# Cross-attention and FFN on one core: operand rows copied inside SBUF, and the attention's small VectorE steps on GpSimd

## The edit

For groups 0 to 5 the store to DRAM and the six loads are replaced by `copy_parts`: twelve DMAs per group, each from one part in `qkp` (128 partitions of 1 KB) to one set of 16 operand rows of 8 KB. A group's copies are issued part by part, high, middle and low, as the parts come out: three of each high part, two of each middle part, one of each low part. Whoever waited for the store before a part buffer is overwritten waits for the copies. Groups 6 and 7 keep the way through DRAM.

In the attention, VectorE's `split` of the maxima and its `residual` move to GpSimd (the splits of pairs 0 and 1 and the last pair's residual excepted). GpSimd can't take the residual from `mbank`, which is in PSUM, so ScalarE copies it to `ctxT` first (`projected`). GpSimd's own work (`xbo`, the ternary weights, the taps) is interleaved with these in a fixed order. `turn_max` on TensorE and `maxima` on ScalarE come one unit later than before.

```diff
--- before.py
+++ after.py
@@ -40,7 +40,9 @@
     NSETS = NG // 2
     ROUNDS = NSEL // 8
     SEL = 1 + 2 * ROUNDS
-    PROD = 16 * 6
+
+    DIRECT = NG - 2
+    PROD = [16 * 12] * DIRECT + [16 * 6] * (NG - DIRECT)
     CHUNKS = 4
     UNUSED = 96 + 320
     FIRST = {(5, 1): 0, (5, 2): 2, (6, 0): 4, (6, 1): 6, (6, 2): 8, (7, 0): 10, (7, 1): 12, (7, 2): 14}
@@ -164,7 +166,7 @@
             stat_step var_ok rstd_ok xn_ok xT_ps cT_ps xT_sb cT_sb q_ps k_ps v_ps qhi_ok khi_ok
             q_less1 k_less1 q_less2 k_less2 qmid_ok kmid_ok qlo_ok klo_ok
             n_ps sq_ok top_step maskT_ok negm_ok m_ps mask_ok v_sb xbo_ok
-            s_done max_ok t_done exp_ok pv_unit cU_ok nat_ps att_step ctxn_ok cT2_ps cT2_sb proj_ps x1_ok
+            s_done max_ok t_done exp_ok pv_unit cU_ok nat_ps att_step ctxn_ok cT2_ps cT2_sb proj_ps proj_sb x1_ok
             nm_hi nm_lo nm_ps nm_ok
             stat3 var3 rstd3 f_step xq_ok xqT_ps xqT_sb y_ps z_ok zmax_ok zsc_ok zr_ok zq_ok zt_ps
             zi_ok o_ps o_ok out_st l_step lsc_ok l_ps l_ok flags_ok seed_ok const_t""".split()
@@ -248,6 +250,17 @@
                 sp.dma_start(scr[g].rearrange("f a h n -> (f a) (h n)").rearrange("r (p t) -> p r t", t=GT),
                              qkp[g][:, :, :, :].rearrange("p f a t -> p (f a) t")).then_inc(part_st[g], 16)
 
+            def copy_parts(g):
+
+                sp.wait_ge(S["clear_ok"], 2 * CHUNKS * (g + 1))
+                for a, q_ok, k_ok in ((0, "qhi_ok", "khi_ok"), (1, "qmid_ok", "kmid_ok"), (2, "qlo_ok", "klo_ok")):
+                    sp.wait_ge(S[q_ok], g + 1)
+                    for s in ((0, 4, 1), (5, 6), (2,))[a]:
+                        sp.dma_start(op_most[s:128:ROWS, g, 1, :, :], qkp[g][:, 1, a, :]).then_inc(prod_in[g], 16)
+                    sp.wait_ge(S[k_ok], g + 1)
+                    for s in ((1, 5, 2), (4, 6), (0,))[a]:
+                        sp.dma_start(op_most[s:128:ROWS, g, 0, :, :], qkp[g][:, 0, a, :]).then_inc(prod_in[g], 16)
+
             def load_products(g, first=0, last=6):
 
                 sp.wait_ge(part_st[g], 16)
@@ -272,16 +285,15 @@
                                  op_last[HI_ROW:128:64, 0, :, :].rearrange("p k t -> p (k t)")).then_inc(ones_in[(g0 + 2) // 4], 16)
 
             for g in range(NG):
-                if g > 0:
+                if g > DIRECT:
                     store_parts(g - 1)
                 if g + 2 < NG:
                     sp.wait_ge(S["cT_ps"], g + 1)
                     load_ctx(g + 2)
                 if g in (1, 2):
                     load_x(sp, 2 * g + 2, 2)
-
-                if g > 1:
-                    load_products(g - 2)
+                if 0 < g <= DIRECT:
+                    copy_parts(g - 1)
                 if g == 3:
                     ones_rows(0, 2)
                 if g == NG - 1:
@@ -330,7 +342,7 @@
                     if g == NG - 2:
                         pool.wait_ge(S["wp_ok"], 4)
                         for early in (2, 3):
-                            pool.wait_ge(part_st[early], 16)
+                            pool.wait_ge(prod_in[early], PROD[early])
                     if op is kop and g == NG - 1:
                         pool.wait_ge(S["cT_ps"], NG)
                         pool.wait_ge(S["q_ps"], NG)
@@ -373,12 +385,24 @@
             pool.wait_ge(S["xn_ok"], NG)
             mask_rows(NSETS - 2)
             pool.wait_ge(S["bo_in"], 32)
-            for g in range(NG):
-                xbo(g)
             projections_over(pool)
-            pool.wait_ge(S["t_done"], UNITS)
-            pool.wait_ge(S["w_step"], 5)
-            pool.wait_ge(S["cw_in"], 32)
+            def split(p):
+
+                pool.wait_ge(S["max_ok"], 8 * (p + 1))
+                pool.wait_ge(S["nm_ps"], p - 1)
+                pool.wait_ge(S["nm_lo"], p)
+                whole = negmax[p % 2][:, :, :].rearrange("p b (f k) -> p b f k", f=2)
+                pool.tensor_copy(nmb[p % 2][:, :, :, 0, :], whole).then_inc(S["nm_hi"], 1)
+                pool.wait_ge(S["nm_hi"], p + 1)
+                pool.tensor_tensor(nmb[p % 2][:, :, :, 1, :], whole, nmb[p % 2][:, :, :, 0, :], ALU.subtract)\
+                    .then_inc(S["nm_lo"], 1)
+
+            def residual(p):
+                pool.wait_ge(S["proj_sb"], p + 1)
+                pool.wait_ge(S["xbo_ok"], p // 2 + 1)
+                xb = x_all[:, p * 2 * D:(p + 1) * 2 * D]
+                pool.tensor_tensor(xb, ctxT[:, :], xb, ALU.add).then_inc(S["x1_ok"], 1)
+
             tstep = [0]
 
             def chain(ins):
@@ -387,17 +411,51 @@
                 pool.wait_ge(S["t_step"], tstep[0])
 
             w1f = w1_n[:, :, :].rearrange("p c d -> p (c d)")
-            for wf, k in ((w1f, 0), (w2_n[:, :], 1)):
+
+            def ternary(wf, k):
                 chain(pool.tensor_scalar(wtmp[:, :], wf, wsc[:, k:k + 1], ROUND, ALU.mult, ALU.add))
                 chain(pool.tensor_scalar(wtmp[:, :], wtmp[:, :], ROUND, 1.0, ALU.subtract, ALU.min))
                 chain(pool.tensor_scalar(wf, wtmp[:, :], -1.0, None, ALU.max))
 
-            chain(pool.tensor_scalar(w1f, w1f, winv[:, 0:1], None, ALU.mult))
-            for c in range(CT):
+            def taps(c):
                 for k in range(TAPS):
                     pool.tensor_scalar(wtap[:, c, k, :], w1_n[:, c, :], cw[:, c, k:k + 1], None, ALU.mult)\
                         .then_inc(S["wtap_ok"], 1)
+
+
+            for g in range(NG // 2):
+                xbo(g)
+            split(2)
+            for g in range(NG // 2, NG):
+                xbo(g)
+            for p in range(3, 7):
+                split(p)
+                residual(p - 3)
+            pool.wait_ge(S["t_done"], UNITS)
+            pool.wait_ge(S["w_step"], 5)
+            pool.wait_ge(S["cw_in"], 32)
+            ternary(w1f, 0)
+            split(7)
+            residual(4)
+            ternary(w2_n[:, :], 1)
+            split(8)
+            residual(5)
+            chain(pool.tensor_scalar(w1f, w1f, winv[:, 0:1], None, ALU.mult))
+            taps(0)
+            split(9)
+            residual(6)
             mask_rows(NSETS - 1)
+            taps(1)
+            split(10)
+            residual(7)
+            taps(2)
+            split(11)
+            residual(8)
+            taps(3)
+            for p in range(12, NP):
+                split(p)
+                residual(p - 3)
+            residual(NP - 3)
 
             for g in range(3):
                 inv_std(S["var3"], S["rstd3"], g + 1)
@@ -441,7 +499,9 @@
                 else:
                     act.wait_ge(S["b_in"], 16 * 4)
                 if g >= 4:
-                    act.wait_ge(part_st[g - 4 if g < 6 else g - 2], 16)
+
+                    old = g - 4 if g < 6 else g - 2
+                    act.wait_ge(prod_in[old], PROD[old])
                 act.wait_ge(S["q_ps"], g + 1)
                 act.activation(qkp[g][:, 1, 0, :], psQ[:, :], ACT.Identity, bias=bq_c[:, 0:1]).then_inc(S["qhi_ok"], 1)
                 act.wait_ge(S["n_ps"], g)
@@ -476,7 +536,14 @@
             def turned(p):
                 act.wait_ge(S["cT2_ps"], p + 1)
                 act.wait_ge(S["proj_ps"], p)
+                if p < NP - 1:
+                    act.wait_ge(S["x1_ok"], p)
                 act.activation(ctxT[:, :], mbank[:, 0:2 * T], ACT.Copy).then_inc(S["cT2_sb"], 1)
+
+            def projected(p):
+
+                act.wait_ge(S["proj_ps"], p + 1)
+                act.activation(ctxT[:, :], mbank[:, 0:2 * D], ACT.Copy).then_inc(S["proj_sb"], 1)
 
             def weights(i):
                 act.wait_ge(S["wtr_ps"], i + 1)
@@ -490,10 +557,12 @@
                         exponentials(t, n)
                         if n % 4 == 0 and beta >= 1:
                             context(beta - 1)
+                        if n % 8 == 1 and beta >= 4:
+                            projected(beta // 2 - 2)
                         if n % 8 == 5 and beta >= 3:
                             turned(beta // 2 - 1)
                     p = 2 * s + n // 8 - 1
-                    if n % 8 == 2 and 2 <= p < NP:
+                    if n % 8 == 3 and 2 <= p < NP:
                         maxima(p)
                     if t == NG - 1 and n in (0, 1, 4, 5):
                         weights((0, 1, 4, 5).index(n))
@@ -761,7 +830,9 @@
                                   ALU.mult).then_inc(S["ctxn_ok"], 1)
 
             def residual(p):
+
                 dve.wait_ge(S["proj_ps"], p + 1)
+                dve.wait_ge(S["x1_ok"], p)
                 dve.wait_ge(S["xbo_ok"], p // 2 + 1)
                 xb = x_all[:, p * 2 * D:(p + 1) * 2 * D]
                 dve.tensor_tensor(xb, mbank[:, 0:2 * D], xb, ALU.add).then_inc(S["x1_ok"], 1)
@@ -775,13 +846,11 @@
                         weigh(p - 1)
                     if n % 8 == 3 and bt >= 2:
                         weigh_rden(p - 1)
-                    ps = 2 * s + n // 8 - 1
-                    if n % 8 == 0 and 2 <= ps < NP:
-                        split(ps)
```

(19 more changed lines are left out.)

## The program it belongs to

```python
x = x + xattn(layernorm(x), ctx, ctx, Wq, bq, Wk, bk, Wv, bv, Wo, bo)
x = x + ffn(layernorm(x), w1, conv_w, conv_b, w2)

def xattn(queries, keys, values, ...):          # 16 heads of 8, all in f32
    q, k, v = (split_heads(a @ W + b) for ...)  # [32, 16, 128, 8]
    q_norm = norm(q, axis=-1)
    _, idx = top_k(q_norm, 64)                  # half of the 128 tokens, per head
    scores = einsum('bhud,bhwd->bhuw', q[idx], k[idx]) / sqrt(8)
    context = einsum('bhuw,bhwd->bhud', softmax(scores), v[idx])
    return zeros.at[idx].set(context) @ Wo + bo

def ffn(x, w1, conv_w, conv_b, w2):             # 128 -> 512 -> 128
    h = bit_linear(x, w1)                       # activations on a grid of 8 bits, weights ternary
    h = silu(depthwise_conv1d(h, conv_w, conv_b))   # 3 taps along the tokens
    return bit_linear(h, w2)
```

## Where the time went without the edit

| | |
|---|---|
| median of 3 runs | 317.95 us (317.13 to 322.63) |
| profiled execution | 319.88 us, span 318.1 us |
| busy in the span | TensorE 88%, VectorE 80%, ScalarE 68%, GpSimd 26% |
| projections | to about 82 us; attention to about 195 us; then the FFN |
| mean granted clock | 0.962 |

### One profiled run, no edit

How to read it: one execution, slowest core, us unless ns; L and a number is a source line. 1 busy time by engine, 2 the same in 40 slices (tenths; PEclk the granted TensorE clock), 3 DMA queues, 4 the chain that set the end, 5 groups by cost and what they waited for, 6 DMA issues and landing times.

```text
span 318.1 us, 8289 instructions
## 1 busy us (share of the span) xinstructions
PE 278.4 (88%) x2996; PEld 163.3 (51%) x3002; DVE 252.9 (80%) x822; ACT 217.7 (68%) x407; POOL 83.6 (26%) x132
## 2 busy tenths in 40 slices
PE   0999877685869899899999999889899999999994
PEld 0655544353545556556666656544455555555552
DVE  7367767777879999999899986737989889885566
ACT  1588865344537687787778878638768769678674
POOL 7557864331292000994000001101101101100000
PEclk9999997879689999999999999999999999999997
DMA  6659999999404454000000000000010100101102
GB/s 168 108 162 284 267 261 300 302 340 356 140 4 101 104 142 105 4 4 8 6 6 4 4 4 5 3 0 0 2 33 1 35 10 23 33 1 34 35 0 66
DMA packets 25275, 27.57 MB, mean 87 GB/s; under 512 B 2566, under 2 KB 23430, under 8 KB 23686
## 3 DMA queue, kind: packets, MB, share of 16 engines
q1 hardware_dynamic: 24438, 26.95, 30.4%
q0 software_dynamic: 512, 0.13, 0.3%
q10 hardware_dynamic: 288, 0.00, 0.0%
HBM read 18.16 MB, written 8.39 MB: 83 GB/s over the span
## 4 chain that ended last, share of the span: by engine, by line
PE 52%; DVE 28%; issue 6%; DMA 5%; ACT 5%; SPq 4%; POOL 0%; DVEq 0%; another core or an unknown queue 0%
PE bank L1261 22%; DVE negmax L681 12%; PE bank L1043 6%; PE bank L1150 6%; PE bank L1007 5%; DMA op_most<-op_most 3%; SPq L259 3%; PE bank L1271 2%; DVE ctxn L759 2%; DMA scr<-qkp 2%; PE bank L1281 2%; PE bank L1181 2%; DVE work L643 1%; DVE xn L628 1%; DVE zmax L832 1%
## 5 line engine op out<-in xcount | busy, mean ns | idle before, releaser
L681 DVE TENSOR_REDUCE negmax<-bank 128x4 f32<-128x512 f32 x128 | 83.2, 683 | 15.4 <-PE bank L1043 14.6
L469 ACT ACTIVATE probs<-bank 128x512 f32<-128x512 f32 x128 | 74.1, 596 | 28.2 <-PE bank L1137 26.5
L1261 PE MATMUL bank<-w1t,xqT 128*128 128x512 f32 x192 | 88.4, 599 | 1.3 <-ACT bank L517 1.3
L1261 PEld LDWEIGHTS bank<-w1t,xqT 128*128 128x128 f32 x192 | 34.2, 190 | 33.8 <-issue 32.0
L357 POOL TENSOR_TENSOR rstd<-vare,minus_half 128x4 f32<-128x4 f32 x16 | 16.8, 1048 | 127.6 <-DVE vare L624 127.3
L1150 PE MATMUL bank<-probs,v_all 128*18 128x128 f32 x1024 | 44.5, 282 | 2.3 <-ACT probs L469 1.3
L1043 PE MATMUL bank<-op_most 64*128 64x128 bf16 x448 | 41.7, 226 | 5.2 <-DVE negmax L681 3.5
L1137 PE MATMUL bank<-op_most 64*128 64x128 bf16 x448 | 43.1, 224 | 0.0
L1043 PEld LDWEIGHTS bank<-op_most 64*128 64x128 bf16 x448 | 25.1, 97 | 24.2 <-DVE negmax L681 13.3
L339 POOL MEMSET op_most<- 128x512 f32 x56 | 26.5, 524 | 11.6 <-DVE xn L628 11.5
L556 ACT ACTIVATE z<-z,zsc 128x512 f32<-128x512 f32 x28 | 18.6, 710 | 15.9 <-DVE zsc L842 15.9
(11 more groups left out here) (136 smaller groups left out, 451.6 us busy)
## 6 DMA issues: line engine op xcount, KB each, us to landing
op_most<-scr SPq DMA_DIRECT2D x42, 256.0 KB, 8.6
scr<-qkp SPq DMA_DIRECT2D x6, 768.0 KB, 6.0
ctx_sb<-in_ctx_dram SPq DMA_DIRECT2D x8, 256.0 KB, 6.0
out_dram<-osb SPq DMA_DIRECT2D x7, 256.0 KB, 2.3
x_all<-in_x_dram SPq DMA_DIRECT2D x3, 512.0 KB, 8.0
scr<-op_most SPq DMA_DIRECT2D x2, 768.0 KB, 10.9
op_last<-scr SPq DMA_DIRECT2D x6, 256.0 KB, 4.6
x_all<-in_x_dram SPq DMA_DIRECT2D x2, 256.0 KB, 3.1
```

What stands on the lines that cost most here:

```text
L469: act.activation(probs[N % PRING][:, :], tbank[n % TRING][:, :], ACT.Exp, scale=SCALE).then_inc(S["exp_ok"], 1)
L681: dve.tensor_reduce(negmax[N // 8 % 2][:, b % 2, h0:h0 + 7:2], sbank[N % SRING][:, :].rearrange("p (h k) -> p h k", h=4), AX.X, ALU.max, n ...
L1261: last = pe.matmul(ybank[b][:, :], xqT[u][:, b, tap:tap + T], w1t[:, tap, :], start=False, stop=(tap == TAPS - 1), skip_group_check=True)
```

## Expected

Full DMA engines and SyncE's issuing were to bound the projection stage, TensorE the attention once VectorE was relieved. Terms: 317.95 + 0 (projections) - 3.5 (attention) + 1.5 (GpSimd's first split), about 316 us, range 306 to 324.

## On the chip

Change in run time: +3.9%.

The changed kernel takes 330.46 us (median of 4 runs, 330.22 to 331.35), the kernel before 318.89 us beside it. The ratio is 1.0387 with a 95% interval of 1.0326 to 1.0448: slower by about 12 us. The prediction was 316 us, in a range of 306 to 324.

A forecast was written before the change was run, and what follows sets the result against it.

The forecast's parts named there:

- The split of pair 2: Early attention, GpSimd: four residual preparations, half of 9.84 us, must run before its first split, costing some 1.5 us.
- The projection stage: Before the attention: no store and DRAM trip, but twelve small copies per group; 7 us won to 6 lost, likely even.
- The steady attention: Attention pairs: VectorE loses 0.8 us per pair, TensorE is then the limit; at most 4% of some 90 us, 3.5 us.
- The way to the other side: Projection stage: copies take over 0.8 us each, groups 6 and 7 wait, attention starts 8 us late; 326 us.

## Afterwards

### Why the prediction was wrong

The prediction came to 316 us, 2 us under the kernel before, and gave slower by over 2% one chance in five. Measured were 330.46 us against 318.89 of the kernel before, about 12 us more (ratio 1.0387). The main cause is a term that its sum did not have: at the end of the attention, the first 1/sqrt(variance) of the FFN stood on GpSimd behind a residual that waits 7.48 us for a later projection. VectorE and then TensorE stood still behind it. With that one instruction moved ahead of the residual, and all else of the change kept, the kernel took 323.43 us and the ratio fell from 1.0387 to 1.009.

- **What else GpSimd owes (missing).** The prediction looked at GpSimd once, for the split of pair 2. It treated the residual (adding the attention's result to x) as work that leaves VectorE and priced it by its duration. It did not ask who later needs GpSimd. The FFN's first 1/sqrt(variance), `rstd`, did, in the middle of the last group of the attention: before, GpSimd was idle and answered 0.1 us after the variance; after, the answer started 9.4 us after it. VectorE waited 8.54 us, TensorE behind it 6.33 us, and the way from pair 13 to the FFN's first convolution grew from 15.88 to 24.16 us. With the instruction moved it is 16.29 us. The Trainium skill says in "PSUM — Partial Sum Buffer", section Engine vs sequencer instructions, that the queues of ScalarE, VectorE and GpSimd are "strict FIFO"; the traces agree, since `rstd` had its input from 193.2 us on and started only when the residual ahead of it was done, at 202.60 us.
- **The split of pair 2 (right mechanism, mis-sized).** The split of the maxima stood on GpSimd behind four additions of the output bias, and the prediction put that at 1.5 us. Its own rows gave more: additions from 87.69 us on that take half of 9.84 us end at 92.6, against a split at about 89 before, so 3.6 us. In the changed kernel TensorE waited 2.64 us for the split, VectorE behind it 3.75 us, and TensorE's granted clock was 0.55 to 0.60 in the 8 us around and after it (96 to 104 us). With the split put ahead of all eight additions as well, the clock was 1.00 there and the kernel took 318.83 us instead of 323.43; the ratio fell from 1.009 to 0.9955, about 4.3 us. So the mechanism was seen, and the term was too small by some 3 us. It also depends on when the bias comes: with the copies undone and the same order on GpSimd, VectorE waited 0.90 us there, in the one execution that was profiled.
- **The projection stage (called most likely even, with a loss of up to 6 us).** In the changed kernel the attention started 3.75 us later. The copies alone, put into the kernel before, took 322.26 us, ratio 1.0074 (1.0031 to 1.0116), 2.4 us, and their attention started 1.3 us later in the one execution that was profiled; what makes it 3.75 us with both parts of the change stays open. The arithmetic behind the term held: the 72 copies, with six other transfers among them, lasted from 17.52 to 70.34 us, near the 70 us predicted, and ScalarE's buffer for group 6 came free at 66.76 us where 64 was given. The step that failed was to call this even: a buffer free at 66.76 instead of 60.21 us is a loss, and an earlier start of the copies had nothing to win, since ScalarE waited for no DMA before group 6 in the kernel before either, and the operands of group 0 are first read in group 5. With half of the bytes in each copy ScalarE's wait was 9.88 us against 10.66, so the bytes set little of it.
- **The steady attention (right, half the size).** VectorE lost the three steps per pair, 0.8 us by their durations; as neighbouring instructions overlap a little, its busy time per pair fell by 0.5 us, from 6.48 to 5.94. TensorE was the busiest engine before and after, 19.22 and 19.38 of 20 us, and a pair went from 7.12 to 7.01 us. Over twelve pairs 1.9 us came back (88.09 against 86.15 us), where the ceiling of 3.5 had been put in the sum as if it were the forecast. ScalarE bore its copy of 0.378 us.
- **The way to the other side** that the prediction named, small copies that take more than 0.8 us each, is not what happened: they took 0.62 us each to issue where the queue was not held up, 0.66 on average.

The rival explanation, that the residual became slow because it goes through a copy on ScalarE and an addition of 0.729 us on GpSimd instead of one of 0.416 us on VectorE, is ruled out as the main cause: that way is unchanged in the run that takes the ratio to 1.009. That the copies are the main cause is ruled out twice, by 1.0074 for the copies alone and by 1.0205 (1.0128 to 1.0283) for the attention's part alone. The two add up to 2.8%, against 3.9% for the full change. Their intervals allow that much, so whether one part makes the other dearer stays open. The traces have one candidate, the wait behind the split of pair 2: VectorE's is 3.75 us with both parts and 0.90 with the attention's part alone, one execution each.

### What to carry to other kernels

Before work moves to an idle engine, list everything that engine still owes to others from there to the end, in its program order: a queue with a wait in it delays all that stands behind, however short, and a share of 26% busy says nothing about it. Place what others are waiting for ahead of what itself has to wait. And when one DMA becomes two smaller ones, count issues beside bytes: on a queue that is issuing without a pause, the copies' number can set when the last one lands.

### What the runs showed of the hardware

- **A hole in TensorE's work cost more than itself.** In the changed kernel's hole TensorE idles from 204.1 to 210.4 us, and its granted clock falls to the lower of the two levels, 1.2 of 2.4 GHz, also in the window after it, in which it works again (the last three numbers of a row: granted clock, DMA share, GB/s):

```profile
200.00:205.00 5.00, 3.86 (x73) 2.34 (x72) 1.30 (x5) 4.23 (x9) 1.73 (x2) 1.00 0.02 3
205.00:210.00 5.00, 0.00 (x0) 0.00 (x0) 4.60 (x25) 0.00 (x0) 0.00 (x0) 0.56 0.00 0
210.00:215.00 5.00, 4.59 (x46) 2.91 (x46) 3.27 (x12) 1.58 (x3) 1.02 (x1) 0.50 0.00 0
```

  A projection there took 1.15 us of the chain where it takes 0.64 at the full clock. With the `rstd` moved, the clock stays at 1.00 throughout 190 to 220 us. The shorter hole near 95 us, where TensorE waited 2.64 us for the split of pair 2, had the lower clock behind it too: 0.55 and 0.60 from 96 to 100 and from 100 to 104 us (the kernel before had 0.57 from 92 to 96 us and 1.00 from 96 on).
- **Issuing a copy of 128 KB took as long as one of 64 KB or a load of 256 KB**, 0.60 to 0.63 us per DMA where nothing held the queue up. It is no price for every DMA: the store of 768 KB took 0.37 us. The Trainium skill, "DMA: Bandwidth & Descriptors", section Issuing engines are not separate DMA queues, calls the sequencer's time to initiate a DMA "usually small relative to the DMA itself". Here it was not small: a copy of 64 KB took 0.62 us to issue and a median of 2.1 us from issue to landing, the 72 issues took 47 of the 52.8 us from the first to the last, and at half of the bytes the wait behind them stayed at 9.88 us.
- **A small VectorE step beside GpSimd's additions was six times slower.** In the kernel before, the split of pair 2 ran while GpSimd added the bias, and took 1.27 and 1.18 us instead of the usual 0.19 each:

```profile
88.96 1.27 DVE L692 TENSOR_TENSOR nmb<-negmax 128x32 bf16<-128x32 f32 x1
90.27 1.18 DVE L694 TENSOR_TENSOR nmb<-negmax,nmb 128x32 bf16<-128x32 f32 x1
```

  The Trainium skill, "SBUF — State Buffer", section Who interferes with whom, says that a VectorE instruction with two SBUF inputs contends with a GpSimd instruction that reads SBUF; these rows agree, as both steps have two (the first is the maximum of `negmax` with itself). With the copies alone the first of the two began at 90.29 us, just ahead of the additions at 90.38, and took 0.18 us; the second, beside them, took 1.18. The change took 2.4 us of such work off VectorE, which is how the kernel before lost part of its lead of 3.75 us by the first reciprocal (93.69 against 94.65 us), ahead of the split that comes too late on GpSimd.
